# Self-attention of a gated cross-attention block: two units scored in fp32 by half units, the maxima folded into the masked queries

## The chip, the cores and the metric

One core of a Trainium2 chip runs the whole kernel in one launch. The metric is the device time of the kernel in microseconds; the prediction is a time, a range, and the chances that the changed kernel is faster, the same, or slower by 2%.

## What is computed

A decoder block of four stages on x (2 x 512 x 128) with a context of 2 x 77 x 128: bidirectional attention to the context with a tanh gate, a routed layer of 8 experts, a transformer block (self-attention with 16 heads of 8, cross-attention, feed-forward), and a routed layer of 24 experts with layer norms. The change lies in the self-attention of the third stage only. All is fp32 in the reference:

```python
NH, HD, SCALE = 16, 8, 8 ** -0.5
def _attn(q, k, v):                       # q, k, v: (batch 2, 16 heads, 512, 8)
    s = jnp.einsum('bhqd,bhkd->bhqk', q, k) * SCALE
    p = jax.nn.softmax(s, axis=-1)
    return jnp.einsum('bhqk,bhkd->bhqd', p, v)
# x = x + merge(_attn(heads(xn @ W_sq), heads(xn @ W_sk), heads(xn @ W_sv))) @ W_so
```

The softmax subtracts the maximum over the keys of each row of scores; the kernel does so too, and needs the maxima before the exponentials.

## The kernel before

**Units and steps.** The self-attention is cut into 8 units of four heads (four units for each batch), and a unit into 4 steps of 128 keys: 32 steps in all. A step has two score pairs (two heads x 128 keys x 512 queries each, into two PSUM banks), one exponential of ScalarE for each pair (L841, 128x1024), and four value products (L1821) that add 128 keys to the unit's output in bank 6. After a unit its output is copied (L829), transposed (out_transposes) and divided by the sums (normalize, L1354 and L1356).

**Two forms of score.** The common form (score_pair, L1802) is one bf16 product 72 deep: queries and keys are split into three bf16 parts each, which POOL and ScalarE make (L579, L584, L791); SyncE stores the parts (L447) and loads them packed into Q9 and K9 (load_packed, L457 and L459, six transfers for each unit). Rows 72 to 74 hold the negated maxima against ones, so a product 75 deep subtracts the maximum as well. The other form is fp32 on 32 rows (direct_scores, L1780, and lead_tiles, L1765): the heads of a unit lie in four groups of 32 rows of the keys kf, and a masked copy of the queries (qmask) has zeros in the other heads' rows.

**Maxima.** They are found ahead of the scores: a row tile (128 queries x 512 keys of one head) is computed with queries and keys swapped (score_row_tile, L1751), and VectorE reduces it (L1347). The first 22 of 128 row tiles are made in fp32 as 11 pairs (L1765, reduced two at a time by L1339); they belong to unit 0 and the first half of unit 1. Sixteen maxima per query block of a unit are then split into bf16 parts by POOL (split_maxima, L596 to L599), turned by TensorE (max_rows, L1771), negated by ScalarE (L767), and sent by a transfer of ScalarE's queue into rows 72 to 74 of Q9 (load_max, L775).

**Steps that don't wait for that transfer.** In steps 0 and 1 (fp32 scores) and in steps 4 and 5 (bf16, 72 deep) the maxima are subtracted by short products (less_max, L1787): for each head four 128-column products of a selecting column with the negated maxima, added to the scores in PSUM.

**Order.** All engines run in the order written; TensorE's is the loop at L1875. The list tiles_of gives how many row tiles a step carries (0, 6, 6, 6, 5, 5, 5, 5, then 4). They rotate through three banks (RING), and ring_free makes TensorE wait until VectorE has reduced the tile that was three places before. max_step is the step after whose values a unit's maxima are turned, MAX_SENT the step in which they are sent. Ahead of the loop (L1834 to L1858) come the projections of queries, keys and values of both batches, between the lead pairs. SyncE's order is L463 to L479: parts of batch 0, packed loads of units 1, 0 and 2, parts of batch 1, the other loads.

## Time and profile before

| | us |
|---|---|
| median of three runs | 436.71 (428.08 to 438.79) |
| profiled execution | 424.12 |
| its span, first to last instruction | 422.4 |
| TensorE busy in it | 376.0 (89%) |
| VectorE busy | 262.4 (62%) |
| ScalarE busy | 209.4 (50%) |

The span is cut by stages at the times of the trace: the self-attention's first product starts at 109.87 us and its last exponential ends at 228.47. Engines are named as in the trace: PE is TensorE (PEld its weight loads), DVE VectorE, ACT ScalarE, POOL GpSimd, SPq and ACTq the transfer queues of SyncE and ScalarE. An fp32 product is two instructions in the trace. In a timeline row the bracket at the end tells how long the engine had been idle and what released it.

### The profile page before, as it was taken

To read this page: it belongs to the slowest core of one execution; us is meant where nothing else is said; L and a number is where in the kernel's file an instruction comes from. 1 tells how busy PE (TensorE), PEld (TensorE's weight loads), DVE (VectorE), ACT (ScalarE), POOL (GpSimd) and SP (SyncE) were. 2 spreads that over 40 slices of the span, in tenths; PEclk is the share of its full clock that TensorE was granted. 3 is DMA by queue.
4 is the path that set the end of the run, shared out by engine and by line. 5 is a ranking of instruction groups with operands and counts; after the bars stand their busy time and mean duration, and the time that the engine had idled before them with its cause. 6 is when DMAs were issued, how large, how long until landed. Compare 5 with 4: busy or idle time off the path is not lost.

```text
span 422.4 us, 7201 instructions
## 1 busy us (share of the span) xinstructions
PE 376.0 (89%) x2733; PEld 215.6 (51%) x2740; DVE 262.4 (62%) x666; ACT 209.4 (50%) x338; POOL 114.5 (27%) x157
## 2 busy tenths in 40 slices
PE   8899799799889989999998899986997899999970
PEld 2776449684333232323332576544574424677860
DVE  5528853232885879898824786626369677673327
ACT  4223312220664557677787496654735544655300
POOL 4210378752272063000000000020000046651342
PEclk9859599999999999999999999998999998889995
DMA  4499612314044552000000000003999677331232
GB/s 118 116 132 310 224 51 80 98 38 121 6 114 142 156 127 68 0 2 3 3 1 2 0 0 2 1 2 138 392 310 290 219 250 247 99 105 39 52 92 62
DMA packets 33727, 44.48 MB, mean 105 GB/s; under 512 B 4162, under 2 KB 19530, under 8 KB 33692
## 3 DMA queue, kind: packets, MB, share of 16 engines
q1 hardware_dynamic: 30596, 36.89, 30.0%
q0 software_dynamic: 2688, 7.02, 5.9%
q8 instruction: 22, 0.36, 0.4%
q10 hardware_dynamic: 408, 0.10, 0.1%
q14 instruction: 13, 0.11, 0.1%
HBM read 31.67 MB, written 12.21 MB: 104 GB/s over the span
## 4 chain that ended last, share of the span: by engine, by line
PE 51%; DVE 12%; DMA 6%; ACT 6%; issue 4%; POOL 3%; SPq 0%; POOLq 0%; DVEq 0%; ACTq 0%
PE ps L1821 6%; PE ps L1537 6%; PE ps L2136 6%; PE ps L1751 6%; PE ps L1802 5%; PE ps L2165 3%; PE ps L1942 2%; PE ps L1995 2%; PE ps L2086 2%; PE ps L1706 2%; PE ps L1951 2%; PE ps L1692 2%; DMA R<-h_d,srow 1%; ACT R L880 1%; POOL R L666 1%
## 5 line engine op out<-in xcount | busy, mean ns | idle before, releaser
L841 ACT ACTIVATE R<-ps 128x1024 f32<-128x1024 f32 x64 | 62.9, 1022 | 28.9 <-PE ps L1802 19.7
L1347 DVE TENSOR_REDUCE early<-ps 128x1 f32<-128x512 f32 x106 | 66.7, 685 | 8.4 <-PE ps L1751 8.0
L1537 PE MATMUL ps<-ident,R 128*77 128x128 f32 (+1 forms) x216 | 33.0, 287 | 7.2 <-DMA R<-disp_d 2.8
L1537 PEld LDWEIGHTS ps<-ident,R 128*77 128x77 f32 (+1 forms) x216 | 24.8, 148 | 26.4 <-issue 9.9
L1751 PE MATMUL ps<-R 72*128 72x512 bf16 x106 | 35.6, 382 | 0.7 <-DVE early L1347 0.6
L655 POOL DMA_INDIRECT R<-h_d,srow x16 | 16.7, 1046 | 71.8 <-DMA h_d<-ff 64.8
L1802 PE MATMUL ps<-R 75*128 75x512 bf16 (+1 forms) x120 | 34.8, 379 | 0.1
L1821 PE MATMUL ps<-R,vaug 128*9 128x512 f32 x256 | 33.5, 595 | 0.6 <-ACT R L841 0.6
L1541 PE MATMUL ps<-early,ones_b 128*128 128x512 bf16 x102 | 27.0, 415 | 1.9 <-POOL ident L515 1.6
L560 POOL DMA_INDIRECT disp_d<-R,srow x16 | 16.9, 1056 | 28.6 <-DVE srow L1240 24.1
L1751 PEld LDWEIGHTS ps<-R 72*128 72x128 bf16 x106 | 9.5, 96 | 26.5 <-DVE early L1347 17.9
L1942 PE MATMUL ps<-R 128*128 128x308 f32 x64 | 19.4, 427 | 1.8 <-DVE R L1405 1.8
L880 ACT COPY R<-ps 77x512 f32<-77x512 f32 x32 | 17.0, 580 | 7.2 <-PE ps L1537 7.2
L2136 PE MATMUL ps<-R 128*128 128x264 bf16 x144 | 19.6, 303 | 0.9 <-ACT R L966 0.9
L596 POOL CAST mparts<-early 128x16 bf16<-128x16 f32 x8 | 1.6, 196 | 68.6 <-DVE early L1347 68.3
L2136 PEld LDWEIGHTS ps<-R 128*128 128x128 bf16 x144 | 15.1, 107 | 6.3 <-issue 1.7
L1303 DVE TENSOR_SCALAR R<-ps,vcol 128x256 f32<-128x256 f32 x16 | 7.0, 479 | 17.9 <-PE ps L1692 17.9
L1402 DVE TENSOR_REDUCE small<-ps 128x8 f32<-128x616 f32 x16 | 12.8, 798 | 8.5 <-PE ps L1942 8.4
L1541 PEld LDWEIGHTS ps<-early,ones_b 128*128 128x128 bf16 x106 | 10.6, 103 | 14.4 <-issue 2.4
L573 POOL DMA_INDIRECT y_d<-R x16 | 15.6, 974 | 8.3 <-issue 4.2
L2086 PE MATMUL ps<-R 128*32 128x512 f32 x144 | 16.5, 595 | 0.8 <-ACT R L937 0.8
L2165 PE MATMUL ps<-R 128*32 128x128 f32 x576 | 16.3, 273 | 0.9 <-ACT R L966 0.9
(355 smaller groups left out, 731.6 us busy)
## 6 DMA issues: line engine op xcount, KB each, us to landing
R<-in_L_ffn_W_dram SPq DMA_DIRECT2D x1, 6144.0 KB, 21.3
h_d<-R SPq DMA_DIRECT2D x12, 256.0 KB, 3.0
R<-k_d SPq DMA_DIRECT2D x24, 96.0 KB
R<-q_d SPq DMA_DIRECT2D x24, 96.0 KB
R<-in_L_ffn_w_dram SPq DMA_DIRECT2D x1, 2048.0 KB, 17.3
h_d<-ff SPq DMA_DIRECT2D x6, 256.0 KB, 2.5
disp_d<-R SPq DMA_DIRECT2D x1, 1032.0 KB, 12.2
R<-disp_d SPq DMA_DIRECT2D x4, 258.0 KB, 4.0
```

What stands on the lines that cost most here:

```text
L841: s.activation(probs[idx % 4], ps[:, 2 * (idx % 2):2 * (idx % 2) + 2, :].rearrange("p b t -> p (b t)"), ACT.Exp, scale=QK_SCALE).then_inc( ...
L880: s.copy(PT[t // TB][:, h:h + 4, (t % TB) * P:(t % TB + 1) * P], ps[0:J, 4 + j, :].rearrange("p (h q) -> p h q", h=4)).then_inc(c_PT, 1)
L1347: v.tensor_reduce(mcol[:, u, col:col + 1], bank(ring_bank("row", n)), AX.X, ALU.max).then_inc(s1_max, 1)
L1537: return m.transpose(dst, src, ident[0:k, 0:k])
L1541: m.matmul(ps[:, at, 0:columns], ones_b[:, :], zeros[:, 0:columns // 2].bitcast(BF16), start=True, stop=True)
L1751: m.matmul(bank(ring_bank("row", n)), Q9[0:KQ, b, h, t * P:(t + 1) * P], K9[0:KQ, b, h, :], start=True, stop=True).then_inc(s1_mm, 1)
L1802: ins = m.matmul(bank(2 * (idx % 2) + j), K9[0:depth, b, h, kt * P:(kt + 1) * P], Q9[0:depth, b, h, :], start=True, stop=not by_rows)
L1821: ins = m.matmul(ps[32 * hh:32 * hh + HD + 1, 6, :], vaug[:, b * TB + kt, 4 * hh + hg, :], probs[(2 * st + hh // 2) % 4][:, (hh % 2) * SEQ ...
L1942: ins = m.matmul(ps[:, 2 * (un % 2) + j, 0:4 * J], qcT[:, t * P:(t + 1) * P], kbd[:, t // TB, h:h + 4, :].rearrange("p h j -> p (h j)"), s ...
L2086: ins = m.matmul(ps[32 * j:32 * j + 32, W1_BANKS[i % 3], :], slots1T[:, M1 * e + 32 * blk:M1 * e + 32 * blk + 32], W1[:, e, :], start=True ...
L2136: ins = m.matmul(ps[:, chunk_bank(4 * gr + f) + half, 0:CG // 2], hparts[(2 * gr + b) % 6][:, part, f * P:(f + 1) * P], slot1h[gr + TB * b ...
L2165: ins = m.matmul(ps[32 * j:32 * j + 32, BLOCK_BANK[blk] + part, quad % 4 * D:(quad % 4 + 1) * D], hid1T[f][:, M1 * e + 32 * blk:M1 * e + 3 ...
```

## The change

Units 0 and 1 (batch 0) are computed wholly in fp32 from qmask and the keys, by half units: first all four steps of heads 0 and 1 of the unit, then all four of heads 2 and 3. All 32 row tiles of these units are fp32 pairs. VectorE writes the maxima of a pair into the columns 3 and 35 (first half) or 67 and 99 (second half) of a cleared tile (maxof); TensorE transposes that tile, so that the maxima come to lie along a row of each head's 32-row group that holds no other thing; VectorE subtracts the result from qmask there (less_max_of). The keys are a copy (kmax) with ones in that row, so the product of 32 rows gives the score less the maximum. The short products are gone in every step, and all row_of with them. Units 0 and 1 of batch 0 need no packed loads; their places in Q9 and K9 hold kmax, maxof and two more buffers for the exponentials. The third unit's maxima, which come first of the split ones, go by the transfer like the others, and its scores wait for it. Row tiles begin in step 4, with five a step until step 11. ScalarE loads the table of the exponential right after its second root, ahead of the projections' copies.

```diff
-LEAD_BANK = (4, 6, 0, 4, 6, 0, 4, 6, 4, 4, 6)
-DIRECT_STEPS = 2
-MAX_SENT = [0, 4] + [4 * u - 2 for u in range(2, UNITS)]
-BY_ROWS = (0, 1, 4, 5)
-RING = (4, 5, 7)
+DIRECT = 2
+SPARE = 3
+PAIRS = [(u, half, t) for u in range(DIRECT) for half in range(2) for t in range(TB)]
+PAIR_BANK = (4, 6, 0, 4, 6, 4, 6, 4, 4, 4, 4, 4, 4, 6, 4, 6)
+LESS_BANK = ((1, 0), (6, 7), (7, 5), (4, 6))
+MAX_SENT = [None] * (DIRECT + 1) + [4 * u - 1 for u in range(DIRECT + 1, UNITS)]
+RING = (7, 4, 5)
...
-        tiles_of = [0, 6, 6, 6, 5, 5, 5, 5] + [4] * (TB * UNITS - 7)
+        tiles_of = [0, 0, 0, 0, 5, 5, 5, 5, 5, 5, 5, 5] + [4] * (TB * UNITS - 11)
...
-        early_max_step = {3: 1}
-        for u in range(2, UNITS):
-            max_step[TB * (u - 1) + 1] = u
+        for u in range(DIRECT + 1, UNITS):
+            max_step[TB * u - 2] = u
...
@@ SyncE
-            load_packed(0, 1)
-            load_packed(0, 0)
             load_packed(0, 2)
+            load_packed(0, 3)
             sp.wait_ge(parts_ready, 3)
             store_parts(1, k_d, kparts)
             sp.wait_ge(parts_ready, 4)
             store_parts(1, q_d, qparts)
-            load_packed(0, 3)
             load_packed(1, 0)
...
@@ POOL
+            for half in range(2):
+                ins = g.memset(maxof[half], 0.0)
+            ins.then_inc(kbd_ready, 1)
...
-            split_maxima(0)
...
-            for u in range(1, UNITS):
+            for u in range(DIRECT, UNITS):
                 split_maxima(u)
...
@@ ScalarE
             std_of(2, 2, [1])
-            evac_projection(0, 0)
+            s.activation(tmp8[0:1, 0:1], ident[0:1, 0:1], ACT.Exp)
+            evac_projection(0, 0, 3)
             act.wait_ge(vc_ready, 4)
-            evac_projection(0, 1)
+            evac_projection(0, 1, 2)
             s.activation(qmask[1], bank(2), ACT.Identity, bias=hmask[:, 1, 1:2], scale=hmask[:, 0, 1:2]).then_inc(qk_ready, 1)
             cast_rest(krest, kparts, 0, 1)
-            evac_xT(2, V_LN1, [1], 3)
+            evac_values(0, 3)
+            s.activation(kmax, kf[:, 0:SEQ], ACT.Identity, bias=hmask[:, 0, SPARE:SPARE + 1],
+                         scale=keep[:, 0:1]).then_inc(act_made, 1)
+            evac_xT(2, V_LN1, [1], 2)
             cast_rest(qf[:, 0:SEQ], qparts, 0, 2)
-            evac_values(0, 2)
-            evac_projection(1, 0)
-            evac_projection(1, 1)
-            cast_rest(kf[:, SEQ:N], kparts, 1, 3)
-            evac_values(1, 3)
-            s.activation(tmp8[0:1, 0:1], ident[0:1, 0:1], ACT.Exp)
-            cast_rest(qf[:, SEQ:N], qparts, 1, 4)
-            negate_max(0, 6)
+            evac_projection(1, 0, 3)
...
+            for u in range(DIRECT):
+                for kt in range(TB):
+                    if u:
+                        act.wait_ge(pv_mm, TB * (u - 1) + kt + 1)
+                    exp_pair(TB * u + kt, 0)
+                    if u == 0 and kt == 0:
+                        cast_rest(kf[:, SEQ:N], kparts, 1, 3)
+                    if u and kt == 0:
+                        evac_oT(u - 1, pv_mm, TB * u)
+                for kt in range(TB):
+                    if u or kt >= 2:
+                        act.wait_ge(pv_mm, TB * u + kt - 1)
+                    exp_pair(TB * u + kt, 1)
+                    if u == 0 and kt == 1:
+                        evac_projection(1, 1, 7)
+                    elif u == 0 and kt == 2:
+                        evac_values(1, 7)
+                    elif u == 0 and kt == 3:
+                        cast_rest(qf[:, SEQ:N], qparts, 1, 4)
+            for st in range(TB * DIRECT, TB * UNITS + 1):
+                if st == TB * DIRECT:
+                    negate_max(DIRECT, ring_bank("max", DIRECT))
+                    load_max(DIRECT)
...
@@ VectorE
+            def pair_max(k):
+                u, half, t = PAIRS[k]
+                at, first = PAIR_BANK[k], 64 * half + SPARE
+                dve.wait_ge(s1_mm, k + 1)
+                v.tensor_reduce(maxof[half][:, t, first:first + 33:32], ps[:, at:at + 2, :], AX.X, ALU.max).then_inc(s1_max, 1)
+            def less_max_of(u, half):
+                rows, n = slice(64 * half, 64 * half + 64), 2 * u + half
+                for part, cols in enumerate((slice(0, 3 * P), slice(3 * P, SEQ))):
+                    dve.wait_ge(max_tp, 2 * n + part + 1)
+                    ins = v.tensor_tensor(qmask[u][rows, cols], qmask[u][rows, cols], ps[rows, LESS_BANK[n][part], cols], ALU.subtract)
+                ins.then_inc(vc_ready, 1)
...
+            for u in range(DIRECT):
+                for half in range(2):
+                    for t in range(TB):
+                        pair_max(TB * (2 * u + half) + t)
+                    less_max_of(u, half)
+            normalize(0, 0, 0, 5)
...
@@ TensorE
+            def direct_scores(u, kt, half):
+                e = exp_at(TB * u + kt, half)
+                if kt == 0:
+                    pe.wait_ge(vc_ready, 4 + 2 * u + half + 1)
+                if e >= 2:
+                    pe.wait_ge(s2_exp, e - 1)
+                for j in range(2):
+                    h = 2 * half + j
+                    rows = slice(32 * h, 32 * h + 32)
+                    ins = m.matmul(bank(2 * (e % 2) + j), kmax[rows, kt * P:(kt + 1) * P], qmask[u][rows, :], start=True, stop=True)
+                ins.then_inc(s2_mm, 1)
...
+            for k in range(4):
+                pair_of_tiles(k)
+            project_values(0, 3)
+            pe.wait_ge(qk_ready, MASK_1)
+            transpose_tiles(xn, ln_out, 2 * T, ln_tp, [1], 2)
+            turn_maxima(0, 0, range(3))
+            pair_of_tiles(4)
+            turn_maxima(0, 0, [3])
+            pe.wait_ge(qk_ready, V_0)
+            project_heads(1, 0, 3)
+            pe.wait_ge(act_made, 4)
+            direct_scores(0, 0, 0)
+            pair_of_tiles(5)
+            pe.wait_ge(qk_ready, K_1)
+            pe.wait_ge(xT_ready, 6)
+            direct_scores(0, 1, 0)
+            pair_of_tiles(6)
+            direct_scores(0, 2, 0)
+            pair_of_tiles(7)
+            turn_maxima(0, 1, range(3))
+            direct_scores(0, 3, 0)
+            turn_maxima(0, 1, [3])
+            direct_scores(0, 0, 1)
+            pair_of_tiles(8)
+            direct_scores(0, 1, 1)
+            pair_of_tiles(9)
+            values(0)
+            project_heads(1, 1, 7)
+            direct_scores(0, 2, 1)
+            pair_of_tiles(10)
+            values(1)
+            pe.wait_ge(qk_ready, Q_1)
+            project_values(1, 7)
+            direct_scores(0, 3, 1)
+            pair_of_tiles(11)
+            values(2)
+            pe.wait_ge(qk_ready, V_1)
+            turn_maxima(1, 0, range(3))
+            turn_maxima(1, 0, [3])
+            values(3)
+            direct_scores(1, 0, 0)
+            pair_of_tiles(12)
+            direct_scores(1, 1, 0)
+            pe.wait_ge(oT_ready, 1)
+            pair_of_tiles(13)
+            direct_scores(1, 2, 0)
+            pair_of_tiles(14)
+            direct_scores(1, 3, 0)
+            pair_of_tiles(15)
+            turn_maxima(1, 1, range(3))
+            out_transposes(0, 5)
+            turn_maxima(1, 1, [3])
+            for kt in range(TB):
+                st = TB + kt
+                n, end = first_tile[st], first_tile[st + 1]
+                row_tiles(n, n + 1)
+                direct_scores(1, kt, 1)
+                row_tiles(n + 1, n + 3)
+                if kt:
+                    values(st - 1)
+                row_tiles(n + 3, end)
+            for st in range(TB * DIRECT, TB * UNITS + 1):
+                if st == TB * DIRECT:
+                    values(st - 1)
+                    ring_free("max", u)
+                    max_rows(u, ring_bank("max", u))
+                    pe.wait_ge(ld_ones, 16)
+                    pe.wait_ge(ld_qk[u], 16 * 6)
+                    row_tiles(n, n + 2)
+                if st < TB * UNITS:
+                    if st % TB == 0:
+                        pe.wait_ge(ld_max[u % 2], 16 * (u // 2))
+                    score_pair(2 * st)
...
```

## Rows read from the trace of the kernel before

**Rows 1.** The profile page, first line: the span and its instructions.
```profile
span 422.4 us, 7201 instructions
```
**Rows 2.** Table of stretches: length, busy PE, PEld, DVE, ACT, POOL; clock; transfers' share, GB/s.
```profile
173.00:185.00 12.00, 12.00 (x71) 3.81 (x70) 10.64 (x19) 8.61 (x10) 0.83 (x4) 1.00 0.01 2
```
**Rows 3.** Timeline of all engines, the lead: start, duration, engine, line, operation, idle before.
```profile
110.85 0.21 ACT L690 ACTIVATE std<-var_eps 128x8 f32<-128x8 f32 x1 [1.03 <-DVE var_eps L1073]
111.89 0.69 ACT L782 ACTIVATE attnT<-ps,vcol 128x512 f32<-128x512 f32 x1 [0.83 <-PE ps L1724]
113.42 1.14 PE L1765 MATMUL ps<-attnT,R 32*128 32x512 f32 x8 [1.57 <-DVE R L1331]
...
122.73 3.68 DVE L1339 TENSOR_REDUCE early<-ps 128x2 f32<-128x1024 f32 x3 [0.18 <-PE ps L1765]
124.44 1.28 ACT L821 ACT_TABLE_LOAD   x1
128.05 1.13 PE L1765 MATMUL ps<-attnT,R 32*128 32x512 f32 x4
129.11 0.62 PE L1787 MATMUL ps<-R,row_of 48*128 48x128 bf16 x8
```
**Rows 4.** Timeline of ScalarE: first exponentials of units 0, 1, 2, and the last two.
```profile
128.16 1.02 ACT L841 ACTIVATE R<-ps 128x1024 f32<-128x1024 f32 x1 [1.35 <-PE ps L1787]
...
144.86 1.02 ACT L841 ACTIVATE R<-ps 128x1024 f32<-128x1024 f32 x1 [1.91 <-PE ps L1787]
...
161.23 1.99 ACT L841 ACTIVATE R<-ps 128x1024 f32<-128x1024 f32 x2 [1.14 <-PE ps L1802]
...
226.53 1.94 ACT L841 ACTIVATE R<-ps 128x1024 f32<-128x1024 f32 x2 [0.75 <-PE ps L1802]
```
**Rows 5.** Timeline, settled steps: value products of two steps, eight row maxima.
```profile
174.21 1.04 PE L1821 MATMUL ps<-R,vaug 128*9 128x512 f32 x8
177.03 1.05 PE L1821 MATMUL ps<-R,vaug 128*9 128x512 f32 x8
...
182.18 5.07 DVE L1347 TENSOR_REDUCE early<-ps 128x1 f32<-128x512 f32 x8
```
**Rows 6.** Chain that ended last, steps without row tiles: start, duration, what.
```profile
216.93 0.98 PE ps L1821 x8
...
219.36 0.98 PE ps L1821 x8
```
**Rows 7.** Timeline of TensorE: four fp32 products of 512 columns one after another.
```profile
294.51 3.70 PE L1995 MATMUL ps<-xT,ff 128*128 128x512 f32 x8 [0.87 <-ACT xT L683]
```
**Rows 8.** Groups by line and form: busy us, mean ns, idle before.
```profile
L1363 DVE TENSOR_TENSOR t<-ps,t 128x512 f32<-128x512 f32 x4 | 2.8, 692 | 7.5 <-PE ps L1871 7.5
```
**Rows 9.** Timeline: transfer of unit 2's maxima, SyncE's last load, weight load that waited.
```profile
154.28 0.73 ACTq L775 DMA_DIRECT2D R<-R  x1
...
159.32 0.64 SPq L459 DMA_DIRECT2D R<-q_d  x1
...
160.54 0.15 PEld L1802 LDWEIGHTS ps<-R 75*128 75x128 bf16 x2 [0.28 <-DMA R<-R]
```
**Rows 10.** Table of stretches, the end of the packed loads (columns as in rows 2).
```profile
164.00:165.00 1.00, 1.00 (x6) 0.33 (x4) 1.00 (x3) 0.86 (x1) 0.42 (x2) 1.00 0.13 33
```
**Rows 11.** The tile q_d: its stores of query parts, from issue to landing.
```profile
DMA to landing us min/median/max: 2.0/2.0/2.3
```
**Rows 12.** Timeline: the last row maximum of unit 1 and the product turning its maxima.
```profile
151.04 0.69 DVE L1347 TENSOR_REDUCE early<-ps 128x1 f32<-128x512 f32 x1 [0.23 <-PE ps L1751]
...
153.00 0.22 PE L1771 MATMUL ps<-ident,mparts 128*48 128x128 bf16 x1 [1.01 <-POOL mparts L599]
```
**Rows 13.** Timeline of TensorE, the last stage: products of 24 rows.
```profile
354.49 2.44 PE L2094 MATMUL ps<-xT,attnT 24*128 24x512 f32 x4
```
**Rows 14.** Table of stretches of TensorE alone: length, busy, clock, transfers' share, GB/s.
```profile
355.00:356.00 1.00, 1.00 (x4) 0.84 0.86 182
...
362.00:363.00 1.00, 1.00 (x9) 0.75 0.69 217
```

More of the change, by code:

```diff
@@ L139, in flamingo_kernel @@
         krest = R0[:, 0:512]
-        qmask = [R0[:, 512 + 512 * u:1024 + 512 * u] for u in range(2)]
+        qmask = [R0[:, 512 + 512 * u:1024 + 512 * u] for u in range(DIRECT)]
+        kmax = r1(0, 512)
+        maxof = [r1(512 + 512 * half, 512).rearrange("p (t c) -> p t c", t=TB) for half in range(2)]
         qcT = r1(16384 + 2048, 1024)
@@ L850, in _ @@
                     std_of(3, 1, [0])
[L851 removed]
+                if st % 4 == 0:
                     evac_oT(st // 4 - 1, pv_mm, st)
@@ L1752, in score_row_tile, with pair_of_tiles @@
                          start=True, stop=True).then_inc(s1_mm, 1)
-            def lead_tiles(*pairs):
-                for k in pairs:
-                    same_bank = [i for i in range(k) if LEAD_BANK[i] == LEAD_BANK[k]]
-                    if same_bank:
-                        pe.wait_ge(s1_max, same_bank[-1] + 1)
-                for k in pairs:
-                    q, pair = k // 2, k % 2
-                    u, t = q // TB, q % TB
-                    for h in (2 * pair, 2 * pair + 1):
-                        rows = slice(32 * h, 32 * h + 32)
-                        ins = m.matmul(bank(LEAD_BANK[k] + h % 2), qmask[u][rows, t * P:(t + 1) * P], kf[rows, 0:SEQ],
-                                       start=True, stop=True)
-                    ins.then_inc(s1_mm, 1)
+            def pair_of_tiles(k):
+                u, half, t = PAIRS[k]
+                same_bank = [i for i in range(k) if PAIR_BANK[i] == PAIR_BANK[k]]
+                if same_bank:
+                    pe.wait_ge(s1_max, same_bank[-1] + 1)
+                for h in (2 * half, 2 * half + 1):
+                    rows = slice(32 * h, 32 * h + 32)
+                    ins = m.matmul(bank(PAIR_BANK[k] + h % 2), qmask[u][rows, t * P:(t + 1) * P], kf[rows, 0:SEQ],
+                                   start=True, stop=True)
+                ins.then_inc(s1_mm, 1)
@@ new lines, in turn_maxima @@
+            def turn_maxima(u, half, tiles):
+                n = 2 * u + half
+                pe.wait_ge(s1_max, TB * n + tiles[-1] + 1)
+                for t in tiles:
+                    ins = tp(ps[:, LESS_BANK[n][t // 3], t * P:(t + 1) * P], maxof[half][:, t, :], P)
+                ins.then_inc(max_tp, 1)
+            def direct_scores(u, kt, half):
[6 more added lines that the diff above has]
+                    h = 2 * half + j
+                    rows = slice(32 * h, 32 * h + 32)
+                    ins = m.matmul(bank(2 * (e % 2) + j), kmax[rows, kt * P:(kt + 1) * P], qmask[u][rows, :], start=True, stop=True)
+                ins.then_inc(s2_mm, 1)
@@ L1769, in max_rows @@
             def max_rows(u, at):
-                pe.wait_ge(max_parts, u + 1)
+                pe.wait_ge(max_parts, u - DIRECT + 1)
                 m.matmul(ps[0:3 * MU, at, 0:P], mparts[:, :, :].rearrange("p i c -> p (i c)"), ident[:, :].bitcast(BF16)[:, 1::2],
                          start=True, stop=True).then_inc(max_tp, 1)
-            def direct_scores(kt):
-                if kt:
-                    pe.wait_ge(s2_exp, 2 * kt)
-                for h in range(4):
-                    rows = slice(32 * h, 32 * h + 32)
-                    m.matmul(bank(h), kf[rows, kt * P:(kt + 1) * P], qmask[0][rows, :], start=True, stop=False)
@@ L1782, in less_max @@
-            def less_max(u, pair):
-                pe.wait_ge(max_neg, u + 1)
-                for h in (2 * pair, 2 * pair + 1):
-                    for t in range(TB):
-                        ins = m.matmul(ps[:, h, t * P:(t + 1) * P], row_of[:, TB * h + t:TB * h + t + 1].to_broadcast([3 * MU, P]),
-                                       mrows[:, u, :], start=False, stop=(t == TB - 1))
-                ins.then_inc(s2_mm, 1)
             def score_pair(idx):
```

190 lines of the change are left out of this document (73 added, 117 removed).

## The prediction

> **What bounds the kernel now.** I read the span first [rows 1], then the table of stretches [rows 2], the order in time of the engines around the lead of the self-attention [rows 3], the exponentials [rows 4], and the order in time of one settled step [rows 5]. The change touches only the self-attention, whose 64 exponentials run from 128.16 to 228.47 [rows 4]; what lies before 110.85 and after the last exponential stays as it is.
>
> The reader is to see three regimes. In a settled step TensorE has no free time: 12.00 of 12 us in the stretch from 173 to 185 [rows 2]. A step is 2.82 us from one group of value products to the next [rows 5]: 0.98 for the values [rows 6], some 0.09 for entering them, so (2.82 - 1.07) / 8 = 0.22 for each of eight 512-column bf16 products. VectorE takes 5.07 / 8 = 0.63 for a row maximum [rows 5], 2.5 for four: second, close behind. Once no row tiles are left a step is 2.43 [rows 6]. Third, the lead and the first two units: their exponentials start at 128.16 and 144.86, the third unit's at 161.23 [rows 4], so a unit takes 16.5 us there against 11.9 later (four steps of 2.82 and a little for transposes). That is where the change works.
>
> **The change, part by part.** The short products that subtract maxima go: 64 of them, eight in 0.62 [rows 3], 5 us of TensorE at most. For units 0 and 1 the scores become fp32 products from the masked queries, and eleven pairs of lead tiles become sixteen. A slot of two pairs on all four row groups runs 1.14; a lone pair runs 1.13, and a product of another form starts 1.06 after its start [rows 3]. So half a unit's scores are free beside tiles of the other half, and cost a full slot alone. Where the next product is of the same form I take (3.70 - 1.14) / 3 = 0.85 [rows 7]. I follow the new order through its waits.
>
> Lead. ScalarE's root ends at 111.06; the table load that stood at 124.44 comes here, 1.28 and some 0.1 for the dummy [rows 3]. K's two copies, 0.69 each, end about 113.8 instead of 113.15, and the first pair starts at 113.9 instead of 113.42. Four pairs of one half run alone, and VectorE needs 1.23 for each [rows 3]: from 115.05 to 119.9. The transposes of those maxima lie behind pair 4's slot and end at 120.85. The subtraction is not in the trace; a 512-column sum out of PSUM takes 0.69 [rows 8], so 0.69 to 1.38 in two pieces; I take 0.85, as both together have 512 columns, half of it ahead of the last transpose: 121.25. K's product of batch 1 (0.85) goes before the first direct slot, whose exponential waits for K's copies on ScalarE: 123.05. That is 5.1 us earlier than before.
>
> Unit 0, second half: it needs pairs 4 to 7, which ride in the direct slots. Each slot waits for an exponential, the second of which waits on ScalarE for POOL's remainder of K; then maxima, transposes, subtraction: 128.3. Unit 1, first half: pairs 8 to 12 share bank 4, so pair 9 waits for the maximum of pair 8 (130.7), and the values, a query projection and a value projection queue behind it; ScalarE's two query copies hold exponential 6 until 135.2. Transposes and the last values end at 140.5. Exponential 8 starts at 141.75, still 3.1 before the old 144.86 [rows 4].
>
> Unit 1, second half: pairs 13 to 15 wait for the output copy and for one another's maxima; the last maximum ends at 148.2, subtraction at 149.1, direct product at 149.2. ScalarE idles from 145.4 to 150.3. Now nothing shares the slot: a step has five row tiles (1.09), a direct slot (1.06), values (1.07): 3.22 us, with 3.17 on VectorE [rows 5]. Four steps end at 162 on TensorE; exponential 15 ends at 160.95.
>
> Third unit. Its maxima are ready by then (the last of its tiles is issued at 158.55), but values, the product that turns them and the negation bring the issue of the transfer to 163.45. TensorE's first score product waits for it, with two row tiles as its only cover, and VectorE, ScalarE and every later tile queue behind. How long? The old transfer for the same unit was issued at 154.28 and a weight load at 160.54 ended its wait on it: 6.3 us [rows 9], in the middle of SyncE's loads, whose last is issued at 159.32 [rows 9] and whose traffic fades to a share of 0.13 by 164 [rows 10]. An undisturbed store takes 2.0 [rows 11]. In the new order SyncE's stores of batch 1 follow the second cast of the queries (139.6), so its 24 loads run from 144.8 to 161.2 and fade by 165.2. The transfer is issued 1.7 us before that: 2.0 + 1.7, landing at 167.2. Bounds: 165.5 and 169.7. Against 160.54 the loss is 6.7 us (4.9 to 9.2): the gain of 5.1 has been spent in the half slots and the wait.
>
> After that, 74 tiles are left instead of 68. Steps 8 to 11 carry 18 tiles instead of 16: 2 x 0.22 = 0.4. One more step carries tiles: 2.82 - 2.43 = 0.4. The fourth unit's last tile is now issued in the step that turns its maxima; from the end of a maximum (151.73) to the turning product took 1.27 [rows 12], of which about 0.5 is uncovered. Later units keep the old distance. Their transfers go out one step later than before, 2.2 us ahead of the first score product, against 2.0 [rows 11]: nothing, or at most 0.2 each, five times.
>
> Sum: 6.7 + 0.4 + 0.4 + 0.5 = 8.0 us, 6 to 11 with the bounds. The profiled execution took 424.12 with a span of 422.4 [rows 1], so its like would take 432.1. The runs shown have a median of 436.71, 12.6 above it, and I set the sum on that: 444.7, 1.8% slower. Two per cent, 8.7 us, is about what a measurement of this kernel can tell from no change.
>
> **The rivals.** First, the transfer is not held up by other traffic and lands after the 2.0 us of an undisturbed one [rows 11], at 165.5: 1.7 less, 443.0. The 6.3 us of [rows 9] speak against it, though they are an upper bound, as TensorE had other work until shortly before. The page "DMA: Bandwidth & Descriptors" of the Trainium skill (Queues, rings and completion order) says that each DMA engine takes turns between the queues that have work; by that rule SyncE's loads would not hold ScalarE's small transfer back, and the sum would be 443.0.
>
> Second, on the other side: the early start is kept. If the slots never hold the exponentials up, the old pace of (161.23 - 128.16) / 16 = 2.07 per exponential from 123.05 on brings the third unit's first to 156.2, 5.1 earlier; with the 1.3 of the later terms the kernel is 3.8 faster: 432.9. For it speaks that the removed 5 us of short products lie on TensorE's path. Against it speak the five lone slots and the missing cover of the transfer. It is decided at exponential 12: before 146 this rival holds, at 150 mine.
>
> Third, the clock falls. It was granted in full through the self-attention [rows 2], but at about 355.7 it went to half of that, 1.2 of 2.4 GHz, while TensorE was busy without a gap with products of 24 rows, and came back at about 362.5 [rows 13, 14]. The new lone pairs use 64 rows, and TensorE idles some 3.7 us before the third unit. Such a stretch of 6.8 us at half speed costs 3.4 where TensorE sets the pace: 448.1. The old lone pair at 128.05 left the clock whole, which speaks against it.
>
> **How the numbers follow.** The forecast gets 0.55, the undisturbed transfer 0.15, the early start kept 0.13, the clock 0.17. Of the forecast's share nearly half lies above 8.7 us, as the sum reaches 11; of the clock's most; of the first rival's little: 0.42 slower by over 2%. Of the second rival's share half lies below 428, where it needs 5 us beyond its own sum and the scatter of the runs (428.08 to 438.79): 0.08 with some of the scatter. The rest, 0.50, is within. The range reaches from the second rival's 433 to 452, the sum's upper end of 11 on the median and the clock's 3.4 and some scatter on the forecast.
>
> **What would show it.** The first exponential at 123 (the lead is right), the ninth at 142 and the thirteenth at 150 (the lone slots are right), a gap of nearly 7 us from the end of the sixteenth to the seventeenth, with TensorE waiting on the transfer, the last exponential near 236.5, and the granted clock full throughout. The prediction is wrong if the thirteenth exponential comes before 147, if the transfer lands within 2 us or later than 6, or if row tiles of steps 4 to 7 run at under 3 us a step.

## The result and the profile after

The kernel after takes 450.5 us (median of 4 runs, 448.31 to 454.05); the kernel before, run beside it, 432.39 (4 runs, 426.58 to 438.79). The ratio is 1.053 with a 95% interval from 1.044 to 1.063: slower. It is taken over fast runs alone; 436.71 and 438.79 of the kernel before lie over 1.5% above its fastest run and count as slow. The forecast was 444.7, 1.8% slower; the whole interval lies above that share.

The profiled execution took 450.21 us. The first line of its page, which answers to [rows 1]:

```profile
span 448.5 us, 7136 instructions
```

The span is 26.1 us longer. To see where, I measure three parts by their first and last instructions. Up to TensorE's first projection of the self-attention it took 113.58 against 109.87, 3.7 more, ahead of the rewritten stage (in the kernels below that have the same code there, the projection starts anywhere between 107.67 and 113.65). From there to the end of the last exponential it took 141.07 against 118.60, 22.5 more. From there to the end, 193.85 against 193.93. So the loss to explain is 22.5 us, in the stage that the change rewrites; the hand-made schedule of the prediction has 236.5 - 109.87 = 126.6 for it, 8.0 more than before.

The lead, timeline of ScalarE and TensorE, answering to [rows 3]:

```profile
114.79 1.28 ACT L821 ACT_TABLE_LOAD   x1
116.19 0.66 ACT L794 ACTIVATE attnT<-ps,vcol 128x512 f32<-128x512 f32 x1
...
117.52 5.20 PE L1807 MATMUL ps<-attnT,R 32*128 32x512 f32 x16 [1.95 <-issue]
...
122.65 2.08 PE L1758 MATMUL ps<-wx,xT 128*128 128x128 f32 x8
```

TensorE is free for 1.95 us while ScalarE loads its table and copies K. The four lone pairs then take 5.20, where four fp32 products one after another took 3.70 in [rows 7], and the projection of the values takes 2.08 where the same eight products took 1.16 in the kernel before. These are times at half clock. The table of stretches of TensorE (length, busy, granted clock, transfers) shows where it fell to 1.2 of 2.4 GHz and where it came back:

```profile
119.50:120.00 0.50, 0.50 (x5) 0.58 0.00 0
126.00:126.50 0.50, 0.50 (x4) 0.59 0.00 0
160.50:161.00 0.50, 0.50 (x4) 0.54 0.37 131
177.50:178.00 0.50, 0.50 (x3) 0.89 0.00 0
181.00:181.50 0.50, 0.50 (x3) 0.52 0.00 0
187.50:188.00 0.50, 0.50 (x2) 0.65 0.00 0
```

Each pair of rows is one fall and one return; with the share in each row, the low stretches last 6.8, 17.1 and 6.8 us, 30.7 together. The first covers the lead, the second unit 1's second half, the third begins just behind the wait on the third unit's transfer. Where [rows 2] had a full clock and 12.00 of 12 us busy, the middle one of the three reads (all engines):

```profile
160.00:170.00 10.00, 10.00 (x32) 1.79 (x32) 5.74 (x10) 2.05 (x2) 0.00 (x0) 0.53 0.49 122
...
192.00:204.00 12.00, 11.81 (x67) 3.70 (x70) 10.97 (x19) 8.14 (x10) 0.83 (x4) 1.00 0.01 2
```

TensorE is busy without a gap at 0.53 of its clock while VectorE has work for 5.74 of 10 us: TensorE sets the pace, so lost clock is lost time. The settled stretch behind is nearly as it was before. The exponentials, answering to [rows 4] (first of unit 0, of unit 1, thirteenth, last two of unit 1, first of unit 2), and the transfer, answering to [rows 9]:

```profile
129.70 1.02 ACT L843 ACTIVATE R<-ps 128x1024 f32<-128x1024 f32 x1
...
148.35 1.02 ACT L843 ACTIVATE R<-ps 128x1024 f32<-128x1024 f32 x1 [2.22 <-PE ps L1828]
...
156.85 1.02 ACT L843 ACTIVATE R<-ps 128x1024 f32<-128x1024 f32 x1 [3.71 <-PE ps L1828]
...
165.65 1.02 ACT L843 ACTIVATE R<-ps 128x1024 f32<-128x1024 f32 x1 [4.62 <-PE ps L1828]
171.84 1.02 ACT L843 ACTIVATE R<-ps 128x1024 f32<-128x1024 f32 x1 [5.17 <-PE ps L1828]
...
177.89 1.34 ACTq L787 DMA_DIRECT2D R<-R  x1
180.23 1.15 PE L1845 MATMUL ps<-R 75*128 75x512 bf16 x4 [2.10 <-DMA R<-R]
180.94 1.94 ACT L843 ACTIVATE R<-ps 128x1024 f32<-128x1024 f32 x2 [3.08 <-PE ps L1845]
```

From 165.65 to 171.84 a step is 6.19, where 3.22 was worked out. The transfer, issued at 177.89, releases TensorE at 180.23, 2.3 later.

### The profile page after: what moved, and what is told of

Same layout as the page of the kernel before. It is cut to its first block, busy times and chain, and to the rows that moved or that the text cites. A ratio compares the mean times of both kernels' runs of the same rounds, so it can differ in the third digit from the quotient of the medians.

```text
span 448.5 us, 7136 instructions
## 1 busy us (share of the span) xinstructions
PE 394.0 (88%) x2714; PEld 218.6 (49%) x2720; DVE 264.4 (59%) x669; ACT 208.5 (46%) x337; POOL 112.9 (25%) x151
## 4 chain that ended last, share of the span: by engine, by line
PE 51%; DVE 12%; DMA 8%; ACT 6%; issue 4%; POOL 2%; SPq 0%; DVEq 0%; ACTq 0%; POOLq 0%
PE ps L1581 6%; PE ps L1861 6%; PE ps L1796 5%; PE ps L2214 4%; PE ps L1845 4%; PE ps L1585 3%; PE ps L1828 3%; PE ps L2243 2%; PE ps L1807 2%; DMA R<-h_d,srow 2%; PE ps L2020 2%; DMA R<-R 2%; PE ps L1750 2%; PE ps L1736 2%; PE ps L2029 2%
## 5 line engine op out<-in xcount | busy, mean ns | idle before, releaser
L1386 DVE TENSOR_REDUCE early<-ps 128x1 f32<-128x512 f32 x96 | 60.7, 685 | 17.0 <-PE ps L1796 16.6
L1581 PE MATMUL ps<-ident,R 128*77 128x128 f32 (+1 forms) x232 | 37.1, 294 | 8.2 <-DMA R<-disp_d 2.3
L1581 PEld LDWEIGHTS ps<-ident,R 128*77 128x77 f32 (+1 forms) x232 | 27.5, 152 | 27.0 <-issue 10.7
L1861 PE MATMUL ps<-R,vaug 128*9 128x512 f32 x256 | 37.6, 662 | 0.7 <-ACT R L843 0.7
L1845 PE MATMUL ps<-R 75*128 75x512 bf16 x96 | 28.7, 391 | 3.0 <-DMA R<-R 2.6
L1371 DVE TENSOR_REDUCE R<-ps 128x2 f32<-128x1024 f32 x16 | 19.3, 1223 | 12.5 <-PE ps L1807 12.4
L570 POOL DMA_INDIRECT disp_d<-R,srow x16 | 16.9, 1056 | 31.7 <-DVE srow L1272 27.2
L1807 PE MATMUL ps<-attnT,R 32*128 32x512 f32 x64 | 18.5, 680 | 3.7 <-issue 2.0
L606 POOL CAST mparts<-early 128x16 bf16<-128x16 f32 x6 | 1.2, 197 | 77.1 <-DVE early L1386 77.1
L1828 PE MATMUL ps<-R 32*128 32x512 f32 x64 | 19.0, 692 | 0.9 <-DVE R L1378 0.6
L2214 PE MATMUL ps<-R 128*128 128x264 bf16 x144 | 18.4, 289 | 1.2 <-ACT R L998 0.9
## 6 DMA issues: line engine op xcount, KB each, us to landing
disp_d<-R SPq DMA_DIRECT2D x1, 1032.0 KB, 12.6
```

The source lines that it names most:

```text
L1371: v.tensor_reduce(maxof[half][:, t, first:first + 33:32], ps[:, at:at + 2, :], AX.X, ALU.max).then_inc(s1_max, 1)
L1386: v.tensor_reduce(mcol[:, u, col:col + 1], bank(ring_bank("row", n)), AX.X, ALU.max).then_inc(s1_max, 1)
L1581: return m.transpose(dst, src, ident[0:k, 0:k])
L1807: ins = m.matmul(bank(PAIR_BANK[k] + h % 2), qmask[u][rows, t * P:(t + 1) * P], kf[rows, 0:SEQ], start=True, stop=True)
L1828: ins = m.matmul(bank(2 * (e % 2) + j), kmax[rows, kt * P:(kt + 1) * P], qmask[u][rows, :], start=True, stop=True)
L1845: ins = m.matmul(bank(2 * (idx % 2) + j), K9[0:KM, b, h, kt * P:(kt + 1) * P], Q9[0:KM, b, h, :], start=True, stop=True)
```

## Experiments

"Product without use" means a bf16 product of 512 columns into a PSUM bank that nobody reads (the kernel's own `spin`); the two benches do the like with fp32. All times in this table are differences to the first projection of the same execution, read from the timelines; "exp. 9" is the start of the ninth exponential, and the last column but one is the stage. One profile stands behind each row.

| kernel | exp. 1 | exp. 9 | exp. 13 | exp. 16 | exp. 17 | end of last | clock low, in the stage |
|---|---|---|---|---|---|---|---|
| before | 18.3 | 35.0 | 44.4 | 49.2 | 51.4 | 118.6 | never |
| the prediction's schedule | 13.2 | 31.9 | 40.4 | 50.0 | 58.0 | 126.6 | never |
| after | 16.1 | 34.8 | 43.3 | 58.3 | 67.4 | 141.1 | lead, unit 1, unit 2 |
| e1, lead filled | 13.2 | 31.9 | 40.4 | 55.4 | 64.5 | 138.1 | unit 1, unit 2 |
| e2, products added in steps 4 to 7 | 16.1 | 34.7 | 43.8 | 55.8 | 62.4 | 136.7 | lead, unit 2 |
| e8, lead filled, products added in step 4 | 13.2 | 31.8 | 41.7 | 56.9 | 66.2 | 141.7 | unit 1, unit 2 |
| e10, products added for the empty rows | 17.9 | 36.6 | 45.1 | 66.5 | 77.1 | 158.4 | unit 1, unit 2 |
| e13, table late | 12.6 | 31.3 | 39.8 | 52.7 | 59.6 | 135.0 | unit 1, unit 2 |
| e6, products added in all places | 13.0 | 31.7 | 40.7 | 51.4 | 58.2 | 130.6 | unit 2, 3.4 us |
| e7, as e6, no wait | 13.2 | 31.9 | 40.9 | 51.6 | 56.5 | 127.3 | never |

**e1: TensorE kept busy ahead of the lead.**

```diff
             pe.wait_ge(vc_ready, 4)
...
+            for i in range(8):
+                spin(512)
...
             for k in range(4):
                 pair_of_tiles(k)
```

> The changed kernel with eight bf16 products of 128 rows and 512 columns (0.22 us each) ahead of the first lone pair, where TensorE stood idle for 1.95 us. In the changed kernel the clock went to half about 2 us into the lone fp32 pairs and came back 6.4 us later, which cost 2.9 us against the hand schedule. Theory A (lone pairs on 64 of 128 rows let the clock fall, idle or not): the clock still falls in the lead, perhaps later, and the stage from the first projection to the last exponential stays within 3 us of 141.1. Theory B (the idle time lets it fall): no fall in the lead, the first exponential 2.9 us earlier counted from the first projection (13.2 instead of 16.1). The second fall (26 us, from the second half of unit 1 on) stays by both, as nothing is changed there.

The kernel took 442.78 us. Timeline of TensorE:

```profile
111.60 3.70 PE L1807 MATMUL ps<-attnT,R 32*128 32x512 f32 x16 [0.23 <-issue]
115.24 1.16 PE L1758 MATMUL ps<-wx,xT 128*128 128x128 f32 x8
```

With the free time filled, the same sixteen products take 3.70 instead of 5.20 and the projection 1.16 instead of 2.08. The first, ninth and thirteenth exponentials stand where the prediction put them, to 0.1 us. The stage is 2.9 shorter than in the kernel after: that is what the first fall cost, for 6.8 us at low clock. The fall of unit 1 stays.

**e2: products without use in steps 4 to 7 instead.**

```diff
                 row_tiles(n, n + 1)
+                e = exp_at(st, 1)
+                pe.wait_ge(s2_exp, e - 1)
+                for i in range(4):
+                    spin(512, 2 * (e % 2))
                 direct_scores(1, kt, 1)
```

> The changed kernel with four bf16 products of 128 rows and 512 columns (0.87 us together) ahead of each lone direct product of unit 1's second half (steps 4 to 7), in the PSUM banks that the product then overwrites. Theory A (half-empty fp32 products) and theory B (gaps of TensorE in steps 4 to 7) both say that the clock stays at its upper level through steps 4 to 7, which takes back most of the 11 us that came after the thirteenth exponential, less up to 3.5 us for the added products: the stage from the first projection to the last exponential 131 to 135 us instead of 141.1. If the clock is not what costs the time there, the stage gets 0 to 3.5 us longer.

It took 444.72 us. Stretches of TensorE in the lead and across unit 1's second half:

```profile
113.00:121.00 8.00, 8.00 (x30) 0.57 0.21 49
...
147.00:168.00 21.00, 19.75 (x99) 1.00 0.35 111
```

Now the lead's fall is there and unit 1's is gone: the two falls come and go separately, each with the work in front of it. The added products filled little free time, though. In front of unit 1's fall the kernel after has gaps of 0.80, 0.40, 0.34, 0.25, 0.36 and 0.21 us (from 149.9 to 158.5); of these, 0.80, 0.40, 0.34 and 0.35 are still there in e2. So e2 shows that four more products a step keep the clock here, not whether they do it by filling gaps or as added work. Behind the wait on the transfer the clock fell all the same.

**e4 and e5: does the half-empty array do it?** "Half-empty" means products on 64 of the 128 rows. Both are the kernel before, with the last 32 of the 68 products without use ahead of its attention replaced by eight fp32 pairs without use, on two row groups (e4) or on all four (e5).

```diff
-            for i in range(68):
+            for i in range(36):
                 spin(512)
+            for i in range(8):
+                for h in range(2):
+                    rows = slice(32 * h, 32 * h + 32)
+                    m.matmul(bank(h), wx[rows, W_SQ, :], wx[rows, 0:4, :].rearrange("p w d -> p (w d)"), start=True, stop=True)
```

> The kernel before, with the last 32 of its 68 clock-holding bf16 products ahead of the self-attention replaced by eight lone pairs of fp32 products of 32 rows each (64 of 128 rows in use, one after another, some 7 us, TensorE busy throughout, results not used). Theory A: the clock falls to half within or right after these pairs, and the pairs after the fall take twice as long. Theory B (idle time is the cause): the clock stays, 8 pairs take about 0.86 us each.

> As the run with eight lone pairs, but each slot has four fp32 products on all four groups of 32 rows (128 rows in use). Both theories: the clock stays at its upper level and a slot takes about 0.86 us. If the clock falls here too, then it is the fp32 form of the products, not the empty rows, that lets it fall.

e4 took 425.11 us, e5 426.76. Timeline and stretch of e4:

```profile
102.67 7.13 PE L1839 MATMUL ps<-wx 32*128 32x512 f32 x32
```

```profile
102.00:112.00 10.00, 9.99 (x46) 1.00 0.39 109
```

Lone pairs without free time ahead of them leave the clock whole for 7.13 us, and so do the full slots of e5. The empty rows alone are not the cause, in these 7 us. e5 had a fall elsewhere, from 156 on, behind the 1.0 us of free time that [rows 12] shows in the kernel before, which had none there: the same free time is followed by a fall in one execution and not in another.

**e9 and e13: the table load, alone and undone.** e9 is the kernel before with the load for Exp ahead of K's copies; e13 is the kernel after with the load moved behind the first cast, where ScalarE waits anyway.

```diff
             std_of(2, 2, [1])
-            s.activation(tmp8[0:1, 0:1], ident[0:1, 0:1], ACT.Exp)
             evac_projection(0, 0, 3)
...
             cast_rest(krest, kparts, 0, 1)
+            s.activation(tmp8[0:1, 0:1], ident[0:1, 0:1], ACT.Exp)
             evac_values(0, 3)
```

> The kernel before with one part of the change alone: the load of the table for Exp stands ahead of K's copies, as in the kernel after. It puts TensorE's first lead pair some 0.6 later behind the projection, and the load (1.28) is gone from the exponentials' side. If that extra idle time ahead of the pairs is enough to start the fall, the clock is low for some 6 us in the lead or the first steps and the stage is 2 to 4 longer than 118.6; if the fall also wants the lone pairs that follow in the kernel after, the clock stays full and the stage is 117.5 to 119.

> One part of the change undone: the load of the table for Exp stands behind the first cast of K's remainder, in time in which ScalarE waits for the values, so that K's copies come straight behind the projection as in the kernel before. TensorE's free time ahead of the first lead pair shrinks from 1.95 to some 1.4. If the length of that free time is what starts the first fall, the lead keeps its clock without any product without use: first exponential at 12.4 to 13.2 from the first projection (16.1 in the kernel after), stage about 138, with the fall of steps 4 to 7 left as it is. If the lone pairs start it at any free time, the fall is there as before and the stage is 140 to 141.

e9 took 421.70, e13 441.63. Timeline of TensorE in e9, then in e13:

```profile
112.06 1.14 PE L1765 MATMUL ps<-attnT,R 32*128 32x512 f32 x8 [2.00 <-ACT R L783]
```

```profile
114.87 3.70 PE L1807 MATMUL ps<-attnT,R 32*128 32x512 f32 x16 [1.40 <-issue]
```

In e9 the free time grows to 2.00 and the full slots behind it run at a full clock; its stage is 118.8. In e13 the free time is 1.40, as long as in the kernel before within 0.2, and the fall of the lead is gone without any product without use; its first exponential is even 0.6 earlier than in e1. So, as far as one profile of each kernel can tell, the first fall came with the early table load together with the lone pairs behind it.

**e11 and e12: free time and rows crossed.** The benches of e4 and e5, with about 2 us of free time ahead (56 products, then a wait for the first normalized tile).

```diff
-            for i in range(68):
+            for i in range(56):
                 spin(512)
+            pe.wait_ge(ln_out, 2 * T + 1)
```

> The kernel before with eight lone fp32 pairs on 64 rows without use ahead of its attention, as in the earlier run, but now with some 2 us of free time of TensorE ahead of them (twelve spins fewer and a wait for the first normalized tile). Theory one and theory two both have the fall here, some 2 us into the pairs, with the clock at 0.5 for some 6 us; if the clock stays full, neither holds and what went before in the kernel after (two fp32 projections ahead of the free time) matters as well.

> As the run with 2 us of free time ahead of eight lone pairs, with products on all four row groups in their place. Theory one (free time alone): the same fall as there. Theory two (free time and half-empty array together): the clock stays full in the pairs.

e11 took 444.81 us, e12 429.21. e11, timeline and stretches:

```profile
113.51 11.56 PE L1840 MATMUL ps<-wx 32*128 32x512 f32 x32 [2.13 <-DVE xn L1085]
```

```profile
113.50:115.50 2.00, 1.99 (x10) 1.00 0.00 0
116.00:129.00 13.00, 13.00 (x32) 0.50 0.00 0
```

e12, the same:

```profile
106.22 8.85 PE L1840 MATMUL ps<-wx 32*128 32x512 f32 x64 [2.07 <-DVE xn L1085]
```

```profile
107.50:110.50 3.00, 3.00 (x20) 0.50 0.00 0
111.00:116.00 5.00, 5.00 (x47) 1.00 0.00 0
```

With free time ahead, both benches fall; without it, neither did. Theory one has that right. But full slots get their clock back after some 3.4 us, and the lone pairs don't in all their 11.56: low for 13.7 us. In this crossing free time opened the fall and the half-empty array kept it open; one profile stands behind each corner.

**e10: free time left, products added for the empty rows.** Behind each of the four lone lead pairs, and beside each lone direct product of steps 4 to 7, one fp32 product without use on the other 64 rows.

```diff
             for k in range(4):
                 pair_of_tiles(k)
+                m.matmul(bank(3), wx[64:P, W_SQ, :], wx[64:P, 0:4, :].rearrange("p w d -> p (w d)"), start=True, stop=True)
...
                 direct_scores(1, kt, 1)
+                ring_free("row", n + 1)
+                m.matmul(bank(ring_bank("row", n + 1)), kmax[0:64, kt * P:(kt + 1) * P], qmask[1][0:64, :], start=True, stop=True)
```

> The kernel after with TensorE's free time left as it is, but the idle half of the array filled: behind each of the four lone lead pairs a product without use on the other 64 rows, and beside each lone direct product of steps 4 to 7 another on the 64 rows that it leaves empty. Theory one (free time alone brings the fall; rows don't matter): the clock falls some 2 us into the lead pairs and again in steps 4 to 7, as in the kernel after, and the stage is 137 to 142. Theory two (the half-empty array and the free time bring it together: the kernel before with the table early showed that 2.0 us of free time ahead of full slots does nothing): no fall in the lead, the first exponential at 13 to 14 from the first projection, none or a late one in steps 4 to 7, the stage 127 to 133.

```profile
115.42 1.13 PE L1807 MATMUL ps<-attnT,R 32*128 32x512 f32 x4 [1.90 <-issue]
116.47 1.12 PE L1886 MATMUL ps<-wx 64*128 64x512 f32 x2
```

It took 469.00 us. The edit did not do what it was meant to: the added product runs after the lone pair (116.47 is 1.05 behind 115.42), not beside it, so the array was never fuller, only busier. The lead kept its clock (first exponential at 17.9, with some 4 us of added products), steps 4 to 7 lost it. For the rows this is inconclusive; it does show 1.90 us of free time with no fall behind it. Its last fall, behind the wait on unit 2's transfer, lasted from 187.2 to 214.5, 27.3 us, the longest of all:

```profile
190.00:200.00 10.00, 10.00 (x30) 0.50 0.00 0
200.00:210.00 10.00, 10.00 (x35) 0.50 0.01 3
```

TensorE is busy without a gap there with the scores, row tiles and values of ordinary steps, and not one lone pair: a long fall does not need them.

**e8: one gap or many, in steps 4 to 7?** e1, and eight more products without use ahead of the lone direct product of step 4 only.

```diff
                 row_tiles(n, n + 1)
+                e = exp_at(st, 1)
+                pe.wait_ge(s2_exp, e - 1)
+                for i in range(8 if kt == 0 else 0):
+                    spin(512, 2 * (e % 2))
                 direct_scores(1, kt, 1)
```

> The kernel after with the lead filled by eight products without use, as in the first run, and eight more only ahead of the lone direct product of step 4, in the one gap of nearly 2 us between unit 1's halves. Theory one (a single gap of about 2 us is what starts each fall): no fall in steps 4 to 7, the stage about 131 to 134, a fall at most after the wait on the transfer. Theory two (the many short gaps of steps 4 to 7 together bring it): the fall comes in steps 5 to 7 all the same, later than in the first run, and the stage is 134 to 138.

It took 448.21 us. TensorE, the first steps behind the added products:

```profile
151.76 0.39 PE L1796 MATMUL ps<-R 72*128 72x512 bf16 x1 [0.35 <-DVE early L1386]
152.45 0.38 PE L1796 MATMUL ps<-R 72*128 72x512 bf16 x1 [0.30 <-DVE early L1386]
...
154.35 1.90 PE L1861 MATMUL ps<-R,vaug 128*9 128x512 f32 x8
```

At 154.35 the value products already take 1.90 instead of 1.05. There was no gap of 2 us to fill: in the kernel after TensorE is idle for 0.25 us ahead of this direct product, and the rest of the eight products is added work. Theory one loses its gap by that, and the clock fell all the same. Theory two is not shown either: its fall is there, behind gaps of 0.35 and 0.30 us, but the stage is 141.7, not 134 to 138. The Trainium skill, "TensorE: Matmul & The Clock Gate" (A second HAM failure mode: psum-queue depth-cycling), says that short pauses between groups of products, often enough, make the clock swing between its two levels. The rows of e8 agree; in e2 gaps of 0.40, 0.34 and 0.35 us stand in the same place without a fall, so no run here shows how many are enough.

**e6 and e7: products without use in all three places.** e6 adds to e1 four products without use ahead of the lone direct product of step 4, two in each of steps 5 to 7, and twelve into the wait on the transfer. e7 leaves the twelve out and scores unit 2's first step without its maxima rows, so the wait stands a step later.

```diff
-                    if st % TB == 0:
+                    if st == TB * DIRECT + 1 or st % TB == 0 and st > TB * DIRECT:
                         pe.wait_ge(ld_max[u % 2], 16 * (u // 2))
```

> The kernel after with TensorE's free time filled: eight bf16 products of 512 columns without use ahead of the first lead pair, four ahead of the lone direct product of step 4, two ahead of each other one in steps 4 to 7, and twelve while TensorE waits on the third unit's transfer. Theory (the granted clock falls where TensorE has been left without work, and everything else went by the hand schedule): the clock is full through the self-attention, and from the first projection to the last exponential it takes 126.6 by the hand schedule plus 1 to 2 for the products without use, some 128, which is 9 to 10 more than the 118.6 of the kernel before; time 432 to 435 where the kernel before has 424, ratio about 1.02. Rival (the fp32 products of the half units bring the fall, with or without free time): the stage stays near the 137 to 138 of the runs in which one of the two falls was left, and the clock is low again in steps 4 to 11.

> As the run with all of TensorE's free time filled, but the third unit's first step scores without the rows of its maxima (its exponentials leave out the subtraction of the maxima, so the output is not the reference's), and the wait on the transfer stands one step later, behind which it is hidden; the twelve products of the wait are gone with it. What the wait on the transfer costs by itself: by the prediction's sum the landing takes 3.7, of which two row tiles cover some 0.4, so the stage would be 3 to 3.5 shorter than that run; by the rival of the undisturbed transfer 1.5 to 2.5 shorter; if VectorE's maxima set the pace there, under 1.

e6 took 438.19 us, 1.036 of before (1.029 to 1.042); e7 437.49. Their clocks, first e6, then e7:

```profile
112.00:178.00 66.00, 61.30 (x337) 1.00 0.27 79
...
178.50:179.00 0.50, 0.49 (x2) 0.82 0.00 0
182.00:182.50 0.50, 0.50 (x3) 0.77 0.00 0
```

```profile
115.00:241.00 126.00, 118.46 (x673) 1.00 0.15 42
```

Full from the lead to 178 in e6, with all the fp32 half units, and full through the whole stage in e7. Its remaining fall (3.4 us) stands behind 0.97 us in which TensorE waits for the split of unit 3's maxima; e7 has the same gap and no fall. The transfer of e6:

```profile
160.11 0.64 SPq L471 DMA_DIRECT2D R<-q_d  x1
...
165.04 1.34 ACTq L787 DMA_DIRECT2D R<-R  x1
167.67 1.03 PE L1845 MATMUL ps<-R 75*128 75x512 bf16 x4
```

It lands within 2.6 us, behind added products that end about then. Seventeenth exponential 58.2 in e6, 56.5 in e7: the wait costs 1.7, within the 1.5 to 2.5 of an undisturbed transfer. The stage is 3.3 shorter, as the prediction's sum wanted, but only by chance: the other half of that is e6's last fall.

What the products without use cost in e6 themselves: its lone direct products of steps 6 and 7 follow at 3.76, where the same step at full clock without them took 3.33 in e13 (159.62 to 162.95), and step 4 came 0.35 later than in e1: 2 x 0.43 + 0.35 = 1.2. e6's ratio is above the 1.02 expected of it: of 14.7 us between the profiled spans 12.0 lie in the stage, of which those products make 1.2 and the last fall some 1.7 (17th to 25th exponential 14.8, in e7 13.1); 2.4 lie after the last exponential (196.3 against 193.9), in work that no edit touches.

## Why the prediction missed

**The lead and the half slots: right.** With the clock held, first, ninth and thirteenth exponentials fell at 13.2, 31.9 and 40.4 after the first projection (e1), which is the schedule to 0.1 us; the subtraction took 0.55 + 0.28 against 0.85. The sixteenth came at 51.4 in e6, of which by the estimate above 1.2 are the products without use: 50.2 against 50.0, with a step of 3.33 against 3.22. So the second rival falls. The early start was spent where the prediction said, in the slots that run alone and in the wait.

**The transfer: a term too large.** It was put at 2.0 + 1.7; it took 2.3 in the kernel after, and at most 2.6 in e6, where the added products run until then. That is nearer to the first rival's 2.0. The rule of the Trainium skill, "DMA: Bandwidth & Descriptors" (Queues, rings and completion order), that a DMA engine takes turns between queues, was not put to the test: the last load had been issued 4.9 us earlier in e6, and 11.3 in the kernel after. At full clock the seventeenth exponential comes at 58.2 - 1.2 = 57.0, 5.6 behind the kernel before, where the sum had 6.7.

**What follows the third unit's start: terms too small.** From the seventeenth exponential to the end e7 needs 70.8 against 67.2 before, 3.6 more, where the sum had 1.3. Most of it is free time of TensorE, 3.7 us in e7 and 0.8 before. This stretch of TensorE in e7, in the kernel before, and three gaps of e7:

```profile
170.15:240.95 70.80, 67.11 (x390) 1.00 0.01 2
```

```profile
161.23:228.47 67.24, 66.43 (x395) 1.00 0.03 7
```

```profile
171.32 0.59 PE L1846 MATMUL ps<-R 75*128 75x512 bf16 x2 [0.86 <-ACT R L843]
...
178.08 0.22 PE L1833 MATMUL ps<-ident,mparts 128*48 128x128 bf16 x1 [0.97 <-POOL mparts L609]
...
230.68 1.04 PE L1846 MATMUL ps<-R 75*128 75x512 bf16 x4 [0.47 <-DMA R<-R]
```

The wait for an exponential at 171.32 stood in no term. The split of the fourth unit's maxima was put at about 0.5 uncovered and left 0.97 uncovered. The later transfers, "nothing, or at most 0.2 each", left TensorE without work for 0.7 in all, 0.47 of it before the last unit.

**The sum at full clock: near, by misses that partly cancel.** e7's 127.3, plus 1.7 for the wait, less 1.2 for the products without use, is an estimate of the stage at full clock: 127.8, 9.2 over before, where the sum had 8.0. It was 1.1 too much up to the seventeenth exponential and 2.3 too little behind it.

**The clock: the step that failed.** The prediction's forecast needed "the granted clock full throughout", and its third rival priced a fall as one stretch of 6.8 us, 3.4, at a chance of 0.17. There were three stretches, 30.7 us, and they cost 141.1 - 127.8 = 13.3. Its cause was in part misplaced. "The new lone pairs use 64 rows" alone did nothing in e4, and so the old lone pair at 128.05, which ran between other products, was no evidence against a fall. Two of the three falls stand behind free time: 1.95 us ahead of the lead (filled in e1, no fall), and 2.10 us of waiting on the transfer of unit 2, the third unit. Of the latter the rival gave warning ("TensorE idles some 3.7 us before the third unit"): in all six kernels that left this wait open, of 2.1 to 2.3 us, the clock fell with it, and in e6 and e7, where it was covered, it did not. The first stood in the schedule, the first pair at 113.9 behind a projection that ends near 111.9, and was read as a late start only, never as a condition of TensorE's speed. What brings the longest fall, in steps 4 to 7, is not shown: products added in each of these steps take it away (e2, e6, e7), be it by filling short gaps or as added work. The price was also too small because a fall was taken to have the length of one seen elsewhere: this one lasted 17.1.

**The time in the range: luck.** The measured 450.5 lies between 433 and 452, and near the third rival's 448.1. But the sum was set on the median of 436.71, 12.6 above the profiled execution. On that execution it gave 432.1, and the kernel after was profiled at 450.21. The high base hid most of what the sum lacked.

Of the 26.1 us of the profiled executions, 9.2 are the schedule, 13.3 the clock, both by this estimate, and 3.7 lie ahead of the stage.

What stays open: why one free time is followed by a fall and another of the same length is not; what brings the fall of steps 4 to 7; and whether empty rows prolong one (e13's fall in the same steps ended after some 6.8 us, with the lone direct products of steps 6 and 7, at 159.62 and 162.95, back at 1.13, and e10's longest had none).

## What to carry to other kernels

Before moving work so that TensorE is free for a microsecond or two ahead of a stage that it paces, price the stage at half clock as well, and look for a place where the same free time is covered: here the table load a few instructions later cost nothing, and the first fall was gone in its one profile (e13). A part that looks free on ScalarE can be paid for on TensorE. When a schedule made by hand holds to 0.1 us up to some point and then a step takes twice its sum, read the granted clock of that stretch before anything else.

## What was not expected of the hardware

| run | free time ahead, us | products behind it | clock |
|---|---|---|---|
| e1 | 0.23 | lone pairs | full |
| e13 | 1.40 | lone pairs | full |
| before | 1.57 | full slots, other products between | full |
| e2 | 1.89 | lone pairs | fell, some 6.8 us |
| e10 | 1.90 | lone pairs and 64-row products in turn | full |
| after | 1.95 | lone pairs | fell, 6.8 us |
| e9 | 2.00 | full slots, other products between | full |
| e12 | 2.07 | full slots | fell, 3.4 us |
| e11 | 2.13 | lone pairs | fell, 13.7 us |

The four falls of this table came 1.3 to 2.5 us after work had begun again, so the products that suffer are the ones behind the gap. Behind the wait on unit 2's transfer it came anywhere from 2.5 us after that (e2) to just before it (e13, e10). The length of the gap alone does not decide it (e9, e10). And two fp32 products on different halves of the rows did not run side by side when one was on two groups of 32 rows and the other on 64 (e10).
